# Layer 2's bias moved from TensorE to VectorE, and the middle slot of a four-layer graph network reordered

## What was changed

**The bias.** `layer2` loses its two bias matmuls, and the first product of each bank starts the accumulation. The bias lies as 128 equal rows in its own buffer `bias2_row`, filled by the DMA that filled the old one. After layer 2, VectorE adds it tile by tile: it reads PSUM and `bias2_row`, writes `CUR`, waits for its own write, and takes the statistics from `CUR`. Both normalisations now work in place in `CUR`. The wait for the store of the turn before moves to the first of these adds. The preparation of the two bias rows and of the ones on VectorE goes.

**The order on TensorE in a middle slot.** `transpose_k` moves ahead of `project_lo` of kind 1's first half, and `mix_values` ahead of the second half of kind 1's projections. `transpose_x` moves behind `values_head` of value tile 1.

**The order on ScalarE.** `split_kt` ahead of `split_z(1, 0)`; `split_v(0)` ahead of `normalise`.

**The order on VectorE.** `split_kt` ahead of `last_stats_var`; `split_z(1, 1)` behind the statistics of layer 1's result; `gauss_start`, which reads the Gram's diagonals, ahead of layer 2's statistics; `split_v(0)` ahead of `norm_shift` and `normalise`. Seam slots, loads and stores keep their order.

```diff
             def layer2(s, j):
-                for m in range(NT):
-                    mm(psum[s][:, 2 + m, :], ones_mm[0:2, :], bias2_mm[0:2, :], start=True, stop=False)
...
-                        mm(psum[s][:, 2 + m, :], w2_hi[:, n, cols], XH[s][:, n, :], start=False, stop=False)
+                        mm(psum[s][:, 2 + m, :], w2_hi[:, n, cols], XH[s][:, n, :], start=(n == 0), stop=False)
...
             def middle_slot(s, js, l, r, jr):            # TensorE
                 project_hi(s, js, l, 1, (0, 1))
+                transpose_k(r, jr, 0)
                 project_lo(s, js, l, 1, (0, 1))
-                transpose_k(r, jr, 0)
+                mix_values(r, jr, 0)
                 project_hi(s, js, l, 1, (2, 3))
                 project_lo(s, js, l, 1, (2, 3))
-                mix_values(r, jr, 0)
...
+                values_head(s, l, 1)
                 transpose_x(r, jr, 1)
-                values_head(s, l, 1)
                 values_tail(s, l, 1)
...
             def normalise(s, j, layer):                  # ScalarE
-                if layer == 2:
-                    act.wait_ge(stored[s], j * 16)
-                src, dst = (psum[s][:, 3, :], CUR[s][:, 1, :]) if layer == 2 else (X[s][:, 1, :], X[s][:, 1, :])
+                src = dst = (CUR if layer else X)[s][:, 1, :]
...
             def middle_slot(s, js, l, r, jr):            # ScalarE
+                split_kt(r, jr, 0)
                 split_z(s, js, l, 1, 0)
-                split_kt(r, jr, 0)
...
+                split_v(s, js, l, 0)
                 normalise(r, jr, 2)
-                split_v(s, js, l, 0)
...
             def norm_stats(s, j, layer, tiles=range(NT)):     # VectorE
                         dve.wait_ge(l2_done[s], j * 2 + (n + 1))
-                        src = psum[s][:, 2 + n, :]
+                        if n == 0:
+                            dve.wait_ge(stored[s], j * 16)
+                        tt(CUR[s][:, n, :], psum[s][:, 2 + n, :], bias2_row[:], ALU.add).then_inc(bias_ready[s], 1)
+                        dve.wait_ge(bias_ready[s], j * 2 + (n + 1))
+                        src = CUR[s][:, n, :]
...
             def middle_slot(s, js, l, r, jr):            # VectorE
+                split_kt(r, jr, 0)
                 if jr:
                     last_stats_var(r, jr - 1)
                 split_z(s, js, l, 1, 0)
-                split_kt(r, jr, 0)
                 if jr:
                     last_norm_shift(r, jr - 1)
-                split_z(s, js, l, 1, 1)
...
                 norm_var(r, jr, 1)
+                split_z(s, js, l, 1, 1)
                 squares_l(s, js, l)
                 split_x2(r, jr)
                 spread_l(s, js, l)
+                gauss_start(s, js, l)
                 norm_stats(r, jr, 2)
                 norm_var(r, jr, 2)
+                split_v(s, js, l, 0)
                 norm_shift(r, jr, 2)
                 normalise(r, jr, 2)
-                gauss_start(s, js, l)
                 cosine_start(s, js, l)
-                split_v(s, js, l, 0)
```

More of the change, by code:

```diff
@@ L71, in gnn_stack @@
         bm_col = sbuf("bm_col", [P, NT])
-        bias2_mm = sbuf("bias2_mm", [P, U], F32R)
+        bias2_row = sbuf("bias2_row", [P, U])
         minus_bm = sbuf("minus_bm", [P, NT])
@@ L213, in gnn_stack @@
         x2l_ready = sems("x2l_ready")
+        bias_ready = sems("bias_ready")
         l2_done = sems("l2_done")
@@ L259, in gnn_stack @@
             hi_of["o", l], lo_of["o", l] = ZS[1][:, 0:4, :], ZS[1][:, 4:8, :]
-        bias2_row = full[0][:, 7, :]
-        ones_mm = w_lo[0]["l"][:, 2, P:2 * P]
         DIAG_SLOT = ((3, 1), (1, 0), (2, 0), (3, 0))
@@ L293, in _ @@
                              bm[c * P:(c + 1) * P].unsqueeze(1)).then_inc(small_loaded, 16)
-            sp.dma_start(bias2_row, bias2.unsqueeze(0).to_broadcast([P, U])).then_inc(small_loaded, 16)
+            sp.dma_start(bias2_row[:], bias2.unsqueeze(0).to_broadcast([P, U])).then_inc(small_loaded, 16)
             for l, (g, sg) in enumerate(((gate1, sigma1), (gate3, sigma3))):
@@ L997, in _ @@
             nc.vector.memset(ones[:], 1.0)
-            nc.vector.memset(plain(ones_mm), 1.0)
             dve.wait_ge(adj_loaded, 16 * 5)
@@ L1017, in prepare_adj @@
                 low(w2_lo[:], w2_full, w2_hi[:])
[L1018 to L1022, removed]
             def prepare_gates():
@@ L1080, in normalise @@
             def normalise(s, j, layer):
-                if layer == 2:
-                    dve.wait_ge(stored[s], j * 16)
-                src, dst = (psum[s][:, 2, :], CUR[s][:, 0, :]) if layer == 2 else (X[s][:, 0, :], X[s][:, 0, :])
+                src = dst = (CUR if layer else X)[s][:, 0, :]
                 ts(dst, src, mv[s][:, 0, 0:1], rstd[s][:, 0:1], ALU.subtract,
```

## The program it belongs to

```
x = layernorm(x + L0(x))     # attention over the features: softmax of leaky-relu scores, adj as weights, relu
x = layernorm(x + L1(x))     # two kernels over the nodes (cosine and Gaussian), masked by adj, mixed, times values
x = layernorm(x + L2(x))     # out = einsum('bnf,nm->bmf', x, adj * adj) + bias, bias of 512 features
x = layernorm(x + L3(x))     # as L1, with its own weights
```

## Where the time went without the edit

| | before |
|---|---|
| median of 3 runs | 2078.61 us |
| profiled execution | 2080.11 us |
| its span, first to last instruction | 2078.2 us |
| TensorE (PE) busy | 98% |
| VectorE (DVE) busy | 77% |
| ScalarE (ACT) busy | 51% |
| GpSimd (POOL) busy | 6% |
| mean granted TensorE clock | 0.994 of full speed |

### Profiler output for the unedited kernel

One profiled execution on the slowest core, in us unless ns is written; L12 is line 12 of the kernel. 1 busy time (PEld: TensorE's weight loads), 2 busy tenths in 40 slices (PEclk: granted clock), 3 DMA queues, 4 the chain that ended last, 5 costly groups with the idle time before them and its releaser, 6 DMA issues.

```text
span 2078.2 us, 34638 instructions
## 1 busy us (share of the span) xinstructions
PE 2040.4 (98%) x13500; PEld 1843.5 (89%) x13500; DVE 1607.6 (77%) x4339; ACT 1055.5 (51%) x1965; POOL 132.2 (6%) x198
## 2 busy tenths in 40 slices
PE   7899999999999999999999999999999999999997
PEld 6789889899899989989989998998989898998996
DVE  6577878878787877878777787887878788787875
ACT  5454546445454555546455554645545464554643
POOL 0000010000001000000000001000000100000010
PEclk9999999999999999999999999999999999999998
DMA  4100010000000001010000001000000100101000
GB/s 142 51 3 20 1 41 1 11 31 11 32 1 32 11 11 32 1 41 1 29 13 11 31 1 41 1 11 31 11 31 1 41 1 11 32 3 40 1 21 21
DMA packets 23652, 44.70 MB, mean 22 GB/s; under 512 B 2624, under 2 KB 2880, under 8 KB 23488
## 3 DMA queue, kind: packets, MB, share of 16 engines
q1 hardware_dynamic: 23488, 42.48, 5.9%
HBM read 25.70 MB, written 16.78 MB: 20 GB/s over the span
## 4 chain that ended last, share of the span: by engine, by line
PE 96%; DVE 1%; issue 1%; ACT 1%; DMA 0%; SPq 0%; POOL 0%; ACTq 0%; POOLq 0%; DVEq 0%
PE psum L500 12%; PE psum L485 12%; PE psum L335 10%; PE psum L474 7%; PE psum L475 7%; PE psum L343 6%; PE psum L525 6%; PE psum L526 6%; PE psum L531 6%; PE psum L425 6%; PE psum L339 5%; PE psum L429 3%; PE psum L512 3%; PE psum L581 2%; PE psum L582 1%; PE psum L588 1%
## 5 line engine op out<-in xcount | busy, mean ns | idle before, releaser
L986 DVE TENSOR_TENSOR zs<-psum,zs 128x512 fp32r<-128x512 f32 (+1 forms) x456 | 263.4, 610 | 146.4 <-ACT zs L700 146.2
L700 ACT ACTIVATE zs<-psum 128x512 fp32r<-128x512 f32 (+1 forms) x456 | 229.5, 533 | 142.9 <-PE psum L485 103.6
L500 PE MATMUL psum<-xs,zs 128*128 128x256 f32 x2048 | 275.6, 285 | 0.0
L500 PEld LDWEIGHTS psum<-xs,zs 128*128 128x128 f32 x2048 | 260.0, 191 | 4.9
L700 ACT ACTIVATE full<-psum 128x512 f32<-128x512 f32 x160 | 94.6, 591 | 205.2 <-PE psum L500 110.2
L343 PE MATMUL psum<-ident,full 128*128 128x128 f32 x1220 | 169.8, 276 | 11.8 <-DMA full<-in_L_gnn_wk_dram 5.1
L343 PEld LDWEIGHTS psum<-ident,full 128*128 128x128 f32 x1220 | 140.5, 141 | 30.8 <-DVE full L1085 10.0
L700 ACT ACTIVATE vs<-psum 128x512 fp32r<-128x512 f32 x128 | 76.8, 600 | 176.6 <-PE psum L531 173.0
L425 PE MATMUL psum<-vs,zs 128*128 128x512 f32 x512 | 141.8, 399 | 1.6 <-ACT vs L700 1.6
L335 PE MATMUL psum<-vs,zs 128*128 128x512 f32 x512 | 140.4, 396 | 0.7 <-ACT zs L700 0.7
L1427 POOL TENSOR_TENSOR rstd<-veps,minus_half 128x2 f32<-128x2 f32 x96 | 66.3, 691 | 678.6 <-DVE veps L1073 678.6
(11 more groups left out here) (201 smaller groups left out, 5271.2 us busy)
## 6 DMA issues: line engine op xcount, KB each, us to landing
full<-in_x_dram SPq DMA_DIRECT2D x32, 512.0 KB, 4.1
out_dram<-full SPq DMA_DIRECT2D x32, 512.0 KB, 2.7
full<-in_L_gnn_W_lang_dram SPq DMA_DIRECT2D x2, 1024.0 KB, 5.6
full<-in_L_gnn_W_grav_dram SPq DMA_DIRECT2D x2, 1024.0 KB, 8.4
full<-in_L_gnn_W_O_dram SPq DMA_DIRECT2D x2, 1024.0 KB, 5.3
full<-in_L_gnn_W_V_dram SPq DMA_DIRECT2D x2, 1024.0 KB, 5.4
full<-in_adj_dram SPq DMA_DIRECT2D x1, 256.0 KB, 2.5
full<-in_L_gnn_bias_dram SPq DMA_DIRECT2D x1, 256.0 KB, 7.2
```

What stands on the lines that cost most here:

```text
L500: last = mm(halves(bank)[:, n, :], y[:, e, n * P:(n + 1) * P], HTH[s][:, e, :], start=(y is ZH[s][kind] and e == 0 and n == 0), stop=(y is ...
L700: return nc.scalar.activation(dst, src, func, **kw)
L986: return tt(dst, src, plain(hi), ALU.subtract)
```

## A guess before measuring

TensorE's instruction stream, busy 98% of the span, was taken as the bound. Per middle slot 0.85 - 0.2 = 0.65, taken as 0.64 us; times 32 slots, 20.5 us gained, giving 2058.1 us; range 2051 to 2067 us.

## Timing with the edit

The kernel now needs 1.0% less time.

The changed kernel takes 2057.36 us (median of four runs, 2056.17 to 2059.04); the kernel before, run beside it, 2078.93 us. The ratio is 0.9898, with a 95% interval of 0.9883 to 0.9912: 21.6 us faster. The profiled execution after took 2057.45 us with a span of 2055.6 us.

What follows compares the result with a forecast made beforehand.

Steps and rivals of the forecast that it cites:

- Step 1: At layer 2 in a middle slot, removing the two bias matmuls shortens TensorE's stream by 0.85 us.
- The rival by which the pair is worth two ordinary matmuls: At layer 2, bias matmuls save only 0.46 us; 8.3 us gained in all, 2070.3 us; chance 0.05.
- Step 2: At layer 2's first real matmul, the new order readies x2h early enough: no wait, 0.8 us of slack.
- The rival of a second stall at `mix_values`: A further stall of 0.2 to 0.4 us, most likely at mix_values; 2064 to 2071 us; chance 0.14.
- Step 3: Behind layer 2, VectorE's two bias adds lengthen the chain by 1.5 us, costing TensorE nothing unless transpose_x waits for them.
- the slower rival: Layer 2's longer chain ends last at transpose_x, past 0.8 us of slack; 2096 us if 2 us late; chance 0.04.
- Step 4: At transpose_x, cur0 comes 0.25 us late behind split_v(0) on VectorE; 0.2 us net new stall per middle slot.
- Start: At program start, the bias's one-time preparation on VectorE goes, counted at nothing.

Runs made afterwards that it cites:

- e3: Kernel before with the new order on all three engines, its two bias matmuls kept on TensorE but over all 128 rows: 2081.13 us.
- e1: Changed kernel with the bias added on VectorE, but the old middle-slot order on all three engines: 2103.44 us.
- e5: Changed kernel with transpose_k and mix_values back in their old places on TensorE alone: 2056.06 us.
- e7: Changed kernel with one more VectorE add ahead of each bias add, its result going to an unread spare buffer: 2068.01 us.
- e4: Changed kernel with norm_shift and normalise ahead of split_v(0) on VectorE: 2045.38 us.
- e2: Kernel before with the new middle-slot order on all three engines, the bias still on TensorE as two-row matmuls: 2091.67 us.
- e6: Changed kernel with transpose_x back ahead of values_head(1) on TensorE alone: 2150.31 us.

## Looking back

### Why the prediction was right, step by step

**Forecast.** 2058.1 us against 2057.36 measured; 0.64 us per middle slot against 0.63. The middle slots give 20.2 us; the measured 21.6 us hold an earlier start too, which the sum did not have, so that the time itself came within 0.8 us is in part luck.

**Step 1, the bias matmuls (0.85 us).** Measured 1.53 - 0.66 = 0.87. e3 gives the reason for its size, which the prediction left open between the switch of form and the switch behind the transposes: 0.40 us of it is the two-row form. The rival by which the pair is worth two ordinary matmuls (0.46 us) is right for ordinary ones (0.47) and wrong for these.

**Step 2, no wait at layer 2.** Right in every time: with the 10.85 us added, `add_kv` starts at 1007.23 (predicted 1007.3), `veps` at 1010.40 (1010.45), `split_x2`'s first tile ends at 1012.83 (1012.9), PE takes it at 1013.70 (1013.7). e1 shows that the wait returns without the new order, 0.69 us in the first middle slot of a turn (0.6 was given, read in such a slot) and 0.36 us in the second. One reason was given more weight than it bears: the early mixing on TensorE. By e5 the order of the splits does it alone. The rival of a second stall at `mix_values` did not come: in the changed kernel it starts 1.04 us behind the eight projections' start, where the seam has 1.03:

```profile
992.22 1.20 PE L484 MATMUL psum<-xs,w0g_hi 128*128 128x256 f32 x8
993.26 1.09 PE L334 MATMUL psum<-vs,zs 128*128 128x512 f32 x4
```

**Step 3, the adds (1.5 us on layer 2's chain).** First add at 1016.31 (predicted 1016.33), `veps` at 1019.36 (1019.5). The slack of 0.8 us that the slower rival started from is 0.88 us by e7: the rival's place and its point were right, and the chain just did not reach it.

**Step 4, the transposes (0.25 us of new wait, 0.2 net).** Measured 0.29 in this slot, released by `normalise` behind `split_v(0)`; e4 takes it away and gains 0.35 us per slot, 0.05 of it because the eight transposes run closer. The step took 0.54 us for the normalisation from a row that reads SBUF, which holds for the changed kernel. But it did not say that this is a saving over PSUM, and with it the expectation for e2 was too low by 0.27 us per slot.

**Start (nothing).** In the profiled executions the first `norm_rows` starts 1.8 us sooner, which the sum did not have. The removed preparation does not show as its cause: the second group of its transposes is reached at 133.4 and 133.6 us in e2 and e3, which still have the preparation, and at 134.8 in the changed kernel, which has not. PE's granted clock differs there. The view by stretches over the first 134 us (us; PE busy us and count; granted clock; DMA), before and then after:

```profile
0.00:134.00 134.00, 109.12 (x616) 0.95 0.23 75
```

```profile
0.00:134.00 134.00, 108.48 (x625) 0.96 0.23 75
```

In the kernel before the clock stands at 0.50 for 13.7 us of this part, in the changed one for 10.2. The other kernels go the same way: 13.7 us at 0.50 in e5, which gets there at 135.7, and 6.8 us in e2, e3, e4 and e7, which get there at 133.4 to 133.9. The starts of e5 and the changed kernel are the same program, so the clock's part between these two is 0.9 us. The kernel before has as much time at 0.50 as e5 and gets there at 136.6, another 0.9 us later; that half of the 1.8 us stays open. These are single executions. The four of the changed kernel have a mean granted clock of 0.994 to 0.996 and spans of 2057.3 to 2054.4 us, so an earlier start in one of them is not shown to be an effect of the change.

**What the prediction did not say.** The two halves of the change need each other. The prediction gave the wait that comes back at layer 2 without the new order, but not the larger one at the transposes (1.24 us in e1), and no price for the order by itself. The bias's move alone costs 24.4 us, the order alone 12.6 us, together they gain 21.6.

### What to carry to other kernels

Work that leaves the busiest engine is worth what that engine's next waits allow: before counting the gain, read for each wait behind it how early the thing waited for is ready, and move its producers in the same change. Behind the change, look at the first new wait and ask what stands in front of its producer in its own queue; here two operations that were ready stood behind one that waited, and exchanging them gave another 12 us. To see how much room a chain has, lengthen it by a known amount and subtract what arrives.

### What the runs showed of the hardware

- A pair of two-row float32 matmuls between 128-row ones costs 0.87 us of PE's stream; with 128 rows it costs 0.47.
- An idle time of 1.94 us on an otherwise full PE was followed by the lower clock level in 22 of 32 slots (e6), at a mean cost of 1.58 us on top of the wait. Waits of 1.09 us (e1) were followed by none.
- The same 128x512 normalisation on DVE takes 0.81 us from PSUM and 0.54 us from SBUF.
- Eight transposes take 0.84 to 0.85 us behind a wait and 0.79 us in the stream.
